# Scan phase: softplus summed on TensorE in PSUM, five of eight state pairs multiplied by B on ScalarE, a new order of the steps

### What does this kernel compute?

```python
delta = jax.nn.softplus(jnp.einsum('bkrl,kdr->bkdl', dt, dtproj_w) + dtproj_b[None, :, :, None])
A = -jnp.exp(A_logs)
def step(h, t):
    u_t, d_t, b_t, c_t = t
    h = jnp.exp(d_t[..., None] * A) * h + (d_t * u_t)[..., None] * b_t[:, :, None, :]
    return (h, jnp.einsum('bkdn,bkn->bkd', h, c_t))
```

### What does the change do?

- Five of the eight pairs get their product with B on ScalarE, three on VectorE; a unit then has 80 `outer` instructions and 9 products on VectorE, where it had 64 and 12.
- The steps come in groups of five: three of a ScalarE pair, then two of a VectorE pair.
- Of the four GpSimd operations of the softplus and delta chain two are left (the low part, and delta times u). The logarithm, the low part and the positive part are added by three identity matmuls in PSUM for each 512 columns (`step_sum`), and ScalarE moves the sum out with the bias (`drain_delta`); one ScalarE pass over 1536 columns (line 443) goes.
- The rings of `h` and `hc` have six tiles in place of four; the sum over states runs five steps behind in place of four. `yfwd` shares the tile `ysb`, and the small row tiles share one tile.
- The rows of B and C are loaded pair by pair; those of B are released by VectorE's own products.

```diff
-HRING = 4
+HRING = 6
+CRING = 6
 ARING = 4
-YLAG = 4
-B_AT, DUT_AT = 6, 7
-X_AT = (14, 16, 18)
+YLAG = 5
+SP_PAIRS = 5
+MUL_PAIRS = NS // QN - SP_PAIRS
+LAST = (20, 21, 23)
+OUT_LEAD = 8
+B_AT, DUT_AT = 5, 6
+DELTA_AT = (10, 12, 14)
+X_AT = (16, 18, 19)
 YFWD_AT = 20
-SOFT_AT = (21, 23, 1, 3, 5)
-LOW_AT, LOG_AT, DELTA_AT, DU_AT = 2, 7, 11, 18
+Y_AT = (2, 3, 5)
+SOFT_AT = (21, 23, 0, 1)
+LOW_AT, DU_AT = 1, 16
+AUX = 11
...
         def place(i):
 
-            k = i // QSTEPS
-            return k, 2 * k + i % 2, (i % QSTEPS) // 2
+            p, r = divmod(i, DG + 2)
+            if r < DG:
+                return p, r
+            m = 2 * p + r - DG
+            return SP_PAIRS + m // DG, m % DG
+
+        def slot(pair):
+
+            return (0, 2, 0, 1, 3, 1, 3, 2)[pair]
...
-                def load_quarter(k, q, t0):
-
-                    for j in range(2):
-                        slot = 2 * (k % 2) + j
-                        load_rep(crep[slot], "c", q, (2 * k + j) * QN, t0, crep_loaded[slot])
-                    load_rep(brep[k % 2], "b", q, (2 * k + 1) * QN, t0, brep_loaded[k % 2])
+                def load_c(pair, q, t0):
+                    load_rep(crep[slot(pair)], "c", q, pair * QN, t0, crep_loaded[slot(pair)])
+
+                def load_b(pair, i, q, t0):
+
+                    k = (MUL_PAIRS * i + pair - SP_PAIRS) % 2
+                    load_rep(brep[k], "b", q, pair * QN, t0, brep_loaded[k])
...
+                    def products(step):
+                        sp.wait_ge(prod_done, U * STEPS + (step + 1 + HRING))
+
+                    def multiplied(pair):
+                        sp.wait_ge(mul_done, U * (MUL_PAIRS * DG) + (pair - SP_PAIRS + 1) * DG)
...
+                    products(7)
+                    load_c(7, *now)
+                    multiplied(5)
+                    load_b(7, i, *now)
+                    products(8)
+                    load_c(3, *now)
...
+                def step_sum(W, k):
+
+                    part = slice(k * MM, (k + 1) * MM)
+                    if k == 0:
+                        pe.wait_ge(soft_act, W * 4 + 4)
+                        wait_alone(pe, prep_step, W * 2 + 1, mark)
+                    pe.matmul(ps_x[:, :], ident[:, :], lnx[:, part], start=True, stop=False)
+                    pe.matmul(ps_x[:, :], ident[:, :], low[:, part], start=False, stop=False)
+                    pe.matmul(ps_x[:, :], ident[:, :], rl[:, part], start=False, stop=True).then_inc(aux_filled, 1)
...
+                        if i in DELTA_AT:
+                            k = DELTA_AT.index(i)
+                            pe.wait_ge(aux_drained, at + (5 + k))
+                            step_sum(U + 2, k)
...
-                    elif k == 3:
+                    else:
                         act.activation(lnx[:, :], lnx[:, :], ACT.Ln).then_inc(soft_act, 1)
-                    else:
-                        act.wait_ge(soft_act, done + 4)
-                        act.activation(lnx[:, :], lnx[:, :], ACT.Identity, bias=ln1[:, 0:1]).then_inc(soft_act, 1)
+
+                def drain_delta(at, k):
+
+                    act.wait_ge(aux_filled, at + k + 1)
+                    act.activation(ex[:, k * MM:(k + 1) * MM], ps_x[:, :], ACT.Identity, bias=ln1[:, 0:1]).then_inc(aux_drained, 1)
...
+                        n0 = (i + OUT_LEAD) * (SP_PAIRS * OUTS) // STEPS
+                        n1 = (i + 1 + OUT_LEAD) * (SP_PAIRS * OUTS) // STEPS
+                        while n0 < n1:
+                            p, k0 = divmod(n0, OUTS)
+                            k1 = min(OUTS, k0 + n1 - n0)
+                            if k0 == 0:
+                                act.wait_ge(b_filled, U * STEPS + ((p - 2) * (DG + 2) + DG))
+                            if p == SP_PAIRS and k0 == 0:
+                                act.wait_ge(aux_drained, at + 5)
+                            outer_part(p % SP_PAIRS, parity if p < SP_PAIRS else 1 - parity, k0, k1)
+                            n0 = n0 + k1 - k0
...
-                        if pair % 2:
+                        if pair >= SP_PAIRS:
+                            m = MUL_PAIRS * parity + pair - SP_PAIRS
                             if g == 0:
-                                dve.wait_ge(brep_loaded[k % 2], U * 64 + (k // 2 * 32 + 32))
-                            dve.tensor_tensor(ps_b[:, i % 2, :], ps_b[:, i % 2, :], brep[k % 2][:, :], ALU.mult).then_inc(mul_done, 1)
-                            dve.wait_ge(mul_done, U * (STEPS // 2) + (i // 2 + 1))
+                                dve.wait_ge(brep_loaded[m % 2], U * (16 * MUL_PAIRS) + (32 * (m // 2 + 1) - 16 * MUL_PAIRS * parity))
+                            dve.tensor_tensor(ps_b[:, i % 2, :], ps_b[:, i % 2, :], brep[m % 2][:, :], ALU.mult).then_inc(mul_done, 1)
+                            dve.wait_ge(mul_done, U * (MUL_PAIRS * DG) + ((pair - SP_PAIRS) * DG + g + 1))
                         dve.wait_ge(exp_done, s + 1)
...
-                def make_low(W, done):
-                    pool.wait_ge(soft_act, W * 5 + 3)
-                    pool.tensor_tensor(low[:, :], low[:, :], ex[:, :], ALU.subtract).then_inc(prep_step, 1)
-
-                def make_log(W, done):
-                    pool.wait_ge(soft_act, W * 5 + 5)
-                    pool.wait_ge(prep_step, done)
-                    pool.tensor_tensor(low[:, :], lnx[:, :], low[:, :], ALU.subtract).then_inc(prep_step, 1)
-
-                def make_delta(W, done):
-                    pool.wait_ge(prep_step, done)
-                    pool.tensor_tensor(delta[:, :], low[:, :], rl[:, :], ALU.add).then_inc(prep_step, 1)
-
-                def make_du(W, done):
-                    pool.wait_ge(prep_step, done)
+                pool.sem_inc(prod_done, HRING)
+
+                def make_low(W):
+
+                    pool.wait_ge(soft_act, W * 4 + 3)
+                    pool.tensor_tensor(low[:, :], ex[:, :], low[:, :], ALU.subtract).then_inc(prep_step, 1)
+
+                def make_du(W, drained):
+                    pool.wait_ge(aux_drained, drained)
                     pool.wait_ge(xc_loaded, W * 48 + 48)
-                    pool.tensor_tensor(xu[:, :], delta[:, :], xu[:, :], ALU.mult).then_inc(prep_step, 1)
-
-                make_low(0, None)
```

More of the change, by code:

```diff
@@ L17 @@
 STEPS = NS // QN * DG
-QSTEPS = 2 * DG
 WRAP = 7
@@ L60, in scan_phase @@
         sel = sb("sel", [P, QD])
-        dt_rows = sb("dt_rows", [RK, CH])
-        dt_fold = sb("dt_fold", [2 * RK, MM])
-        dtw = sb("dtw", [2 * RK, 2 * P])
+        rows = sb("rows", [64 + 2 * RK, CH])
+        dt_rows = rows[0:RK, :]
+        b16 = rows[32:32 + NS, :]
+        dt_fold = rows[64:64 + 2 * RK, 0:MM]
+        dtw = sb("dtw", [64 + 2 * RK, 2 * P])
         dtb = sb("dtb", [P, 2])
-        b16 = sb("b16", [NS, CH])
         rates = [sb(f"rates{i}", [P, STEPS]) for i in range(2)]
@@ L191, in _ @@
                 load_rates(0, 0)
-                for k in range(2):
-                    load_quarter(k, 0, 0)
+                for pair in (0, 5, 1, 6):
+                    load_c(pair, 0, 0)
+                for pair in (5, 6):
+                    load_b(pair, 0, 0, 0)
                 sp.wait_ge(aux_drained, 3)
@@ L222, in load_yfwd @@
                     for k in range(2):
-                        sp.dma_start(yfwd[k * QD:(k + 1) * QD, :, :], rows[:, :, ds(t0 + k * MM, MM)]).then_inc(yfwd_loaded, 16)
+                        sp.dma_start(ysb[k * QD:(k + 1) * QD, :, :], rows[:, :, ds(t0 + k * MM, MM)]).then_inc(yfwd_loaded, 16)
                 def turn(U, i, d, before, now, after, second, third):
                     q, od, t0 = after
-                    sp.wait_ge(aux_drained, U * 8 + AUX0)
+                    at = U * AUX + AUX0
+                    def products(step):
+                        sp.wait_ge(prod_done, U * STEPS + (step + 1 + HRING))
+                    def multiplied(pair):
+                        sp.wait_ge(mul_done, U * (MUL_PAIRS * DG) + (pair - SP_PAIRS + 1) * DG)
+                    sp.wait_ge(aux_drained, at)
                     load_dt(*third)
+                    products(2)
+                    load_c(2, *now)
                     sp.wait_ge(y_evacuated, U * 3 + 3)
                     store_y(*before)
[L232 to L236, removed]
+                    products(7)
[4 more added lines that the diff above has]
+                    load_c(3, *now)
                     sp.wait_ge(delta_stored, U * 48 + 96)
@@ L240, in turn @@
                     load_rates(od, 1 - i)
-                    sp.wait_ge(aux_drained, U * 8 + (AUX0 + 5))
+                    sp.wait_ge(aux_drained, at + 5)
                     load_xc(second[0], second[2])
                     load_b16(second[1], second[2])
-                    sp.wait_ge(prod_done, U * STEPS + (2 * QSTEPS + YLAG))
-                    load_quarter(3, *now)
-                    sp.wait_ge(prep_step, U * 4 + (PREP0 + 3))
-                    store_delta(i)
[L248 to L251, removed]
```

(110 more changed lines are left out.)

133 lines of the change are left out of this document (56 added, 77 removed).

### What did one profiled run look like?

The page is one execution under the profiler, slowest core; times in us unless marked ns, Lnnn a source line. Parts: engine busy times, 40 slices in busy tenths (PEclk is TensorE's granted clock), DMA queues, the critical chain, the costliest instruction groups (busy, mean ns, idle before and its releaser), DMA issues. The chain is left out here.

```text
span 9500.6 us, 120637 instructions
## 1 busy us (share of the span) xinstructions
PE 7510.0 (79%) x32268; PEld 3399.6 (36%) x32268; DVE 7943.3 (84%) x6373; ACT 6144.1 (65%) x10208; POOL 6042.3 (64%) x3262
## 2 busy tenths in 40 slices
PE   8997688787887888878888885698688886867777
PEld 2332344344443444444444442233244443322322
DVE  8896599999999999999999996777399998886455
ACT  2321788888888888888888884311388887112454
POOL 2222799999999999999999990000299997000000
PEclk9998799999999999999999998899799998877777
DMA  1322456565665666556565668311256666110000
GB/s 51 87 69 77 111 142 157 147 150 141 155 152 139 151 152 152 142 141 163 143 147 142 153 158 223 98 28 38 57 147 157 150 149 165 35 47 18 14 15 19
DMA packets 389638, 1087.54 MB, mean 114 GB/s; under 512 B 92696, under 2 KB 95413, under 8 KB 384515
## 3 DMA queue, kind: packets, MB, share of 16 engines
q1 hardware_dynamic: 379652, 1019.76, 43.1%
q0 software_dynamic: 8672, 58.64, 2.4%
q10 hardware_dynamic: 896, 4.72, 0.2%
HBM read 857.33 MB, written 225.53 MB: 114 GB/s over the span
## 5 line engine op out<-in xcount | busy, mean ns | idle before, releaser
L617 POOL TENSOR_TENSOR scan_hc<-scan_h,scan_crep 128x1024 f32<-128x1024 f32 x1920 | 4515.5, 2377 | 85.1 <-PE scan_ps_y L313 64.2
L562 DVE TENSOR_TENSOR_SCAN scan_h<-scan_dA,scan_carry,scan_ps_b 128x1024 f32<-128x1024 f32 x1536 | 3536.2, 2336 | 342.1 <-PE scan_ps_b L305 93.1
L419 ACT ACTIVATE scan_dA<-scan_drep,scan_rates 128x1024 f32<-128x1024 f32 x1928 | 2206.0, 1144 | 734.3 <-DVE scan_h L562 725.5
L313 PE MATMUL scan_ps_y<-scan_hc,scan_sel 128*64 128x512 f32 x7712 | 2094.3, 622 | 2.5 <-POOL scan_hc L617 2.5
L460 ACT ACTIVATE scan_outer<-scan_duT,scan_bT 128x192 f32<-128x192 f32 x5168 | 1970.4, 441 | 0.1
L305 PE MATMUL scan_ps_b<-scan_ident,scan_duT 128*128 128x128 f32 x7696 | 1059.3, 281 | 766.1 <-DVE scan_h L562 766.1
L305 PEld LDWEIGHTS scan_ps_b<-scan_ident,scan_duT 128*128 128x128 f32 x7696 | 837.4, 142 | 1397.8 <-DVE scan_h L562 1351.9
L305 PE MATMUL scan_ps_b<-scan_ident,scan_outer 128*128 128x128 f32 x7696 | 1065.3, 282 | 242.3 <-DVE scan_h L562 144.4
L554 DVE TENSOR_TENSOR scan_ps_b<-scan_ps_b,scan_brep 128x1024 f32<-128x1024 f32 x960 | 1160.0, 1208 | 33.9 <-PE scan_ps_b L305 27.0
L305 PEld LDWEIGHTS scan_ps_b<-scan_ident,scan_outer 128*128 128x128 f32 x7696 | 835.9, 142 | 958.4 <-DVE scan_h L562 543.7
L562 DVE TENSOR_TENSOR_SCAN scan_h<-scan_dA,scan_ps_b 128x1024 f32<-128x1024 f32 x384 | 861.0, 2276 | 128.3 <-PE scan_ps_b L305 91.8
(11 more groups left out here) (220 smaller groups left out, 8068.3 us busy)
## 6 DMA issues: line engine op xcount, KB each, us to landing
scan_crep<-scratch_c SPq DMA_DIRECT2D x1296, 256.0 KB, 4.9
scan_brep<-scratch_b SPq DMA_DIRECT2D x648, 256.0 KB, 6.1
scan_drep<-scratch_delta SPq DMA_DIRECT2D x492, 256.0 KB, 8.5
scratch_y<-scan_ysb SPq DMA_DIRECT2D x164, 384.0 KB, 4.5
scan_xu<-scratch_xc SPq DMA_DIRECT2D x84, 512.0 KB, 7.5
scratch_delta<-scan_delta SPq DMA_DIRECT2D x84, 512.0 KB, 7.4
scan_yfwd<-scratch_y SPq DMA_DIRECT2D x80, 384.0 KB, 7.8
scan_xu<-scratch_xc SPq DMA_DIRECT2D x168, 128.0 KB, 8.4
```

Of the source, the lines that this page charges most:

```text
L313: last = pe.matmul(ps_y[k * QD:(k + 1) * QD, g, :], sel[:, :], hc[:, i % HRING, k * MM:(k + 1) * MM], start=(pair == 0), stop=(pair == 2 * ...
L419: act.activation(dA[:, i % ARING, :], drep[parity][g][:, :], ACT.Exp, scale=rates[parity][:, col:col + 1]).then_inc(exp_done, 1)
L562: dve.tensor_tensor_scan(h[:, i % HRING, step], dA[:, i % ARING, step], ps_b[:, i % 2, step], start, ALU.mult, ALU.add).then_inc(scan_done, 1)
L617: pool.tensor_tensor(hc[:, i % HRING, :], h[:, i % HRING, :], crep[slot][:, :], ALU.mult).then_inc(prod_done, 1)
```

### What were the times without the change?

| | |
|---|---|
| time, median of 3 runs | 9494.47 us (9483.72 to 9508.61) |
| profiled execution, its own time | 9502.19 us |
| span of its profile | 9500.6 us |
| mean granted TensorE clock, share of full | 0.934 |
| busy share of the span: VectorE, TensorE, ScalarE, GpSimd | 84%, 79%, 65%, 64% |
| scan steps (1536 with a carry, 384 without) | 1920 |

### Faster or slower?

Change in run time: +5.6%.

The changed kernel takes 10025.18 us (median of 4 runs, 10018.39 to 10031.31), the kernel before 9494.24 us: a ratio of 1.0558, 95% interval 1.0540 to 1.0576. It is 531 us slower. The profiled execution has a span of 10029.8 us.

A forecast was written before the change was run, and what follows sets the result against it. GpSimd bounded the old unit of 72.5 us; afterwards four nearly equal engines set a floor of about 69 us. With 2 us of stalls, 71 us: 120 us saved over 80 units, some 150 with longer rings, giving 9345 us, range 9230 to 9480.

The forecast's parts named there:

- the work of each engine: A unit of 24 scan steps: GpSimd falls to 63.6 us, VectorE to 64.6; ScalarE rises to 68.7, TensorE to 69.
- the step from work to time: In the scan: a floor of about 69 us a unit, put at 71 us with stalls, 1.5 us less than before.
- 2 us of stalls: Per unit, at the sums in steps 10, 12 and 14, where only two PSUM buffers carry TensorE's difference against VectorE.
- the forecast's price of 3.3 us: TensorE's added work for one sum in steps 10, 12 and 14, its identity matmuls priced at 1.1 us each.
- the outer products: ScalarE in the scan: sixteen more a unit, 6.0 us, at 1.13 us for three.
- the three drains of the sum: ScalarE: three drains of 512 columns replace one pass over 1536 and are counted as even.
- The way to the slower side: Scan stalls reach 5 us a unit and ScalarE delays decays: unit 74 us, kernel 9610 us; slower had 0.12.
- the 30 us that the forecast credited to the longer rings: Longer rings hide part of the stalls, raising the expected gain from 120 us over 80 units to some 150.

### Why was the prediction wrong?

The forecast was 9345 us, 150 us less than before; the kernel took 10025 us, 531 us more.

**What held: the work of each engine.** The forecast moved the work of a unit to 63.6 us on GpSimd, 64.6 on VectorE, 68.7 on ScalarE and 69 on TensorE. In the stretch from 2500 to 3000 us the profile of the changed kernel shows 407.12, 416.49, 435.39 and 446.80 us busy of 500; times the unit of 78.8 us, 64.2, 65.6, 68.6 and 70.4. Every sum is within 1.5 us, and GpSimd, which had bounded the unit of 72.5 us, was indeed relieved. TensorE's came out by luck in part: its busy time holds stretches at half the clock. With 15 outer products of ScalarE left out, TensorE ran the same instructions at a clock of 0.99 and was busy 66.9 us a unit.

**What failed: the step from work to time.** The forecast took the largest sum, TensorE's 69 us, as a floor and put 2 us of stalls on top, at the sums: 71 us. Over 1500 to 5500 us a unit took 78.56 us, 8.9 us more than the 69.6 us that TensorE was busy in it. VectorE's waits on TensorE grew from 1.10 us a unit to 11.45, which is nearly three times the 3.6 us of products that it no longer does, and over 80 units that turns the gain into a loss. One unit of the changed kernel on VectorE's timeline (the last number is the wait, before steps 9, 13, 17 and 22):

```profile
2645.96 1.23 DVE L631 TENSOR_TENSOR scan_ps_b<-scan_ps_b,scan_brep 128x1024 f32<-128x1024 f32 x1 [1.34 <-PE scan_ps_b L346]
...
2659.78 1.23 DVE L631 TENSOR_TENSOR scan_ps_b<-scan_ps_b,scan_brep 128x1024 f32<-128x1024 f32 x1 [2.28 <-PE scan_ps_b L346]
...
2673.26 2.35 DVE L639 TENSOR_TENSOR_SCAN scan_h<-scan_dA,scan_carry,scan_ps_b 128x1024 f32<-128x1024 f32 x1 [1.67 <-PE scan_ps_b L346]
...
2689.37 2.35 DVE L639 TENSOR_TENSOR_SCAN scan_h<-scan_dA,scan_carry,scan_ps_b 128x1024 f32<-128x1024 f32 x1 [2.06 <-PE scan_ps_b L346]
```

On average over units 4 to 59 of the first layer, 3.9 us of the waits stand in steps 13 and 17, behind the sums, where the forecast had 2. The other 7.4 us, for which it had no term, stand in steps 9 to 12, behind the B rows and the transposed delta u (3.8 us), and in steps 22 and 23, behind the step products and the sum of the forward result (3.6 us). With one matmul in a sum only the first of the three fell, from 3.9 to 0.5 us; with ScalarE emptying TensorE's small tile ahead of its other work only the other two fell, to 2.4 and 1.1 us.

The second layer shows the longer unit too: 1000 us hold 508 VectorE instructions before, at 36 a unit 70.9 us a unit, and 413 after, at 33 a unit 79.9 us (the kernel before first):

```profile
7000.00:8000.00 1000.00, 835.36 (x4521) 418.60 (x4520) 950.28 (x508) 889.33 (x1507) 980.94 (x395) 0.99 0.62 152
```

```profile
7500.00:8500.00 1000.00, 895.79 (x4224) 442.07 (x4222) 802.34 (x413) 863.90 (x1563) 785.63 (x325) 0.91 0.51 127
```

**The main cause** is that both halves of the change make TensorE late with the scan's input, which only two PSUM buffers cover, and that the two add. With the old split of four and four pairs in alternate steps, and softplus left on TensorE, the kernel took 9754 us, 2.7% over the kernel before; with softplus put back on GpSimd and the new split left, 9766 us, 2.9% over; with both, 10025 us, 5.6% over.

**The half that was foreseen, and in part undersized: the sums.** They sit in TensorE's queue ahead of the next fill. One holds it for 2.65 us, so the forecast's price of 3.3 us was somewhat high; but the 2 us of stalls that it expected there were 3.9. Taking away two of the three matmuls of each sum gave back 314 us. In the kernel with the old split and softplus on TensorE VectorE waited 5.1 us a unit: 3.0 behind the three sums, and 2.1 at the end of the unit, where the step products, moved to later steps to make room for the sums, meet the sum of the forward result.

**The half that was missed: when ScalarE gets to its drains.** The forecast added the outer products to ScalarE's busy time and found room, 68.7 us of 71, and it counted the three drains of the sum as even against the pass that went. It did not ask who waits for ScalarE in the meantime. TensorE reuses one small PSUM tile for all its side work, and each reuse waits until ScalarE has emptied it. With three or four outer products ahead of every drain, ScalarE comes to the B rows late, as its timeline shows:

```profile
2720.32 1.49 ACT L528 ACTIVATE scan_outer<-scan_duT,scan_bT 128x192 f32<-128x192 f32 x4
2721.70 0.27 ACT L515 ACTIVATE scan_bT<-scan_ps_x 128x128 f32<-128x128 f32 x1
```

TensorE, in the same stretch:

```profile
2718.83 0.60 PE L354 MATMUL scan_ps_y<-scan_hc,scan_sel 128*64 128x512 f32 x2
2722.02 0.47 PE L392 MATMUL scan_ps_x<-scan_ident,scan_xu 128*128 128x128 f32 x1 [2.60 <-ACT scan_bT L515]
...
2723.42 1.97 PE L346 MATMUL scan_ps_b<-scan_ident,scan_duT 128*128 128x128 f32 x8
2725.32 1.98 PE L354 MATMUL scan_ps_y<-scan_hc,scan_sel 128*64 128x512 f32 x4
```

The drain takes 0.27 us; TensorE stood for it 2.60 us. Then it also ran slower: the eight transposes of a step took 1.97 us in place of 1.09. Letting ScalarE empty that tile ahead of its other work in the step (all but the sums, whose drain stayed where it was), with no work added or taken away, gave back 375 us (9650 us). Leaving out 15 outer products of a unit, with the order as it was, gave back about the same (9660 us), and TensorE's wait for the B rows was gone. Both edits, drains first and one matmul in a sum, took the kernel to 9378 us, 1.2% under the kernel before. But that kernel leaves two of the three terms out of delta, and TensorE is busy 63.3 us a unit in it, where it was 68.1 with the drains first alone. With all of the work the best that was measured is 9650 us, 1.7% over the kernel before: the gain that the forecast saw was not reached.

**The clock** is a part of the missed half. Over 1500 to 5500 us the granted clock is 0.99 before and 0.95 after. It stayed low, at 0.94, when two thirds of the sums' matmuls were left out, and came back to 0.99 when ScalarE had fewer outer products. In units 4 to 59 of the first layer the trace of the changed kernel has 88 stretches at half the clock (9 before, 23 with fewer outer products): 51 begin behind TensorE's wait for the step product, 35 in step 8, around its wait for the B rows. So the falls of the clock stand with the waits on ScalarE, not with the sums. The Trainium skill, page "TensorE: Matmul & The Clock Gate", section "HAM oscillation — how this bites in real kernels", tells of TensorE falling back to the lower clock after waits between bursts of matmuls; the trace agrees in kind, with 1.97 us against 1.09 us for the same eight transposes after the wait above, but not for every wait: an equal one a unit earlier was followed by no fall. The same TensorE work kept it busy 69.6 us a unit at a clock of 0.95, 68.1 at 0.97 with the drains first and 66.9 at 0.99 with fewer outer products. How much of the 375 us is the wait itself and how much the clock behind it was not separated.

**The way to the slower side** that the forecast named was stalls of 5 us a unit with ScalarE, nearly full, delaying the decays: 9610 us. The stalls came, and larger; the decays were not late (VectorE waited for them 10.3 us in 4000 us). What ScalarE delayed was the emptying of TensorE's tile. Slower had a chance of 0.12; one outcome cannot show that this was too low, though a forecast with all four engines within 6 us of each other and two buffers between them spoke for more.

**What stays open.** The new order of the steps (three of a ScalarE pair in a row) was changed only together with the split, so its own share is not known. The longer rings and the longer lag of the sum over states were in every changed kernel, and no run took them back; the 30 us that the forecast credited to the longer rings is shown by none. With drains first and one matmul in a sum VectorE still waited 4.6 us a unit on TensorE.

### What carries over to other kernels?

When a change brings several engines to nearly equal work, the largest sum is no estimate of the time: go through the steps and ask, for each wait of the in-order engine in the middle, when its partner gets to it, not how busy that partner is. Small drains of a tile that another engine needs back belong ahead of bulk work in the same step; here that order alone was worth 375 us of 10025. An engine's slack per step, not per unit, is what a burst of added work must fit into.

### What did the runs show of the hardware?

TensorE's granted clock fell to half within a unit in a kernel that kept TensorE busy 89% of the time. The windows view of the changed kernel, TensorE alone (stretch, length, busy, clock, DMA share, GB/s):

```profile
2712.00:2720.00 8.00, 6.83 (x44) 1.00 0.25 71
2720.00:2732.00 12.00, 9.98 (x32) 0.57 0.64 152
2732.00:2744.00 12.00, 12.00 (x62) 1.00 0.88 228
```

After the 2.60 us wait the 12 us stretch has a mean clock of 0.57, so most of it ran at half (1.2 of 2.4 GHz), and 32 instructions were done in it where the next 12 us hold 62. An equal wait one unit earlier was not followed by a fall, the first transpose behind it took 0.33 us and not 0.47, so the wait alone does not decide it:

```profile
2643.91 0.33 PE L392 MATMUL scan_ps_x<-scan_ident,scan_xu 128*128 128x128 f32 x1 [2.60 <-ACT scan_bT L515]
```
